# Eight scattered stores of residual rows, each given a second wait on the third chunk of the shared expert

**Trace summary.** How to read it: one execution, slowest core, us unless ns; L and a number is a source line. 1 busy time by engine, 2 the same in 40 slices (tenths; PEclk the granted TensorE clock), 3 DMA queues, 4 the chain that set the end, 5 groups by cost and what they waited for, 6 DMA issues and landing times. The chain is left out here.

```text
span 925.6 us, 12487 instructions
## 1 busy us (share of the span) xinstructions
PE 879.3 (95%) x4660; PEld 511.6 (55%) x4660; DVE 547.3 (59%) x1113; ACT 343.7 (37%) x472; POOL 564.6 (61%) x366
## 2 busy tenths in 40 slices
PE   6999699999999999999999999999899988998995
PEld 2555355545555545555555555544578877875442
DVE  2898557677657667747667747746644611214553
ACT  2245145444435434525444525543242202112332
POOL 0455188898896898887898878895101371103444
PEclk9999899999999999999999999999799998999998
DMA  7112400000001000001000001040399120043320
GB/s 273 34 51 85 137 1 1 23 1 1 1 1 46 24 1 1 1 1 46 23 1 1 1 1 46 1 156 4 95 314 366 49 79 18 17 137 120 121 81 24
DMA packets 44392, 55.18 MB, mean 60 GB/s; under 512 B 3624, under 2 KB 35376, under 8 KB 44336
## 3 DMA queue, kind: packets, MB, share of 16 engines
q1 hardware_dynamic: 38384, 46.56, 15.6%
q0 software_dynamic: 2688, 6.31, 1.9%
q10 hardware_dynamic: 3264, 1.57, 0.6%
HBM read 36.58 MB, written 18.89 MB: 60 GB/s over the span
## 5 line engine op out<-in xcount | busy, mean ns | idle before, releaser
L607 POOL TENSOR_TENSOR accG<-accG,probs 128x1024 f32<-128x1024 f32 (+1 forms) x170 | 405.4, 2384 | 38.2 <-ACT probs L630 23.2
L630 ACT ACTIVATE probs<-st 128x1024 f32<-128x1024 f32 (+1 forms) x208 | 212.9, 1026 | 202.9 <-PE st L794 198.1
L674 DVE TENSOR_REDUCE mxp<-mx 128x1 f32<-128x512 f32 x360 | 231.8, 686 | 60.2 <-PE mx L780 54.6
L816 PE MATMUL av<-probs,V 128*64 128x512 f32 (+1 forms) x832 | 191.7, 598 | 0.0
L780 PE MATMUL mx<-K_hi,Q_hi 64*128 64x512 f32 (+1 forms) x480 | 137.8, 380 | 0.0
L794 PE MATMUL st<-Q_hi,K_hi 64*128 64x512 f32 (+1 forms) x416 | 113.1, 446 | 0.9 <-ACT probs L630 0.9
L816 PEld LDWEIGHTS av<-probs,V 128*64 128x64 f32 (+1 forms) x832 | 55.5, 136 | 105.7 <-issue 83.9
L780 PEld LDWEIGHTS mx<-K_hi,Q_hi 64*128 64x128 f32 x480 | 73.9, 184 | 51.8 <-issue 26.8
L794 PE MATMUL st<-M,ones_r 64*128 64x512 f32 (+1 forms) x416 | 100.8, 391 | 0.0
L794 PE MATMUL st<-Q_hi,K_lo 64*128 64x512 f32 (+1 forms) x416 | 96.6, 392 | 0.0
L794 PE MATMUL st<-Q_lo,K_hi 64*128 64x512 f32 (+1 forms) x416 | 94.5, 394 | 0.0
(11 more groups left out here) (241 smaller groups left out, 1207.7 us busy)
## 6 DMA issues: line engine op xcount, KB each, us to landing
w_gate_up<-in_gate_up SPq DMA_DIRECT2D x4, 2048.0 KB, 19.0
w_down<-in_down SPq DMA_DIRECT2D x2, 2048.0 KB, 14.8
scratch_sorted_x<-zero SPq DMA_DIRECT2D x6, 514.0 KB, 8.8
xs<-scratch_sorted_x SPq DMA_DIRECT2D x24, 128.5 KB, 2.5
scratch_base<-zero SPq DMA_DIRECT2D x6, 512.0 KB, 8.0
base<-scratch_base SPq DMA_DIRECT2D x24, 128.0 KB, 2.0
xT<-in_xT SPq DMA_DIRECT2D x4, 512.0 KB, 7.2
xring<-in_x SPq DMA_DIRECT2D x4, 512.0 KB, 8.6
```

The costliest lines, as they stand in the source:

```text
L607: pool.tensor_tensor(total[0:r], so_far[0:r], probs[0:r, place(S, t)], ALU.add).then_inc(g_add, 1)
L630: act.activation(probs[0:r, place(S, t)], st[g % 2][0:r, :], ACT.Exp, scale=DH ** -0.5).then_inc(a_probs, 1)
L674: dve.tensor_reduce(mxp[:, F % 2, h * QT + i, j:j + 1], mx[h][:, 0:kn], AX.X, ALU.max).then_inc(v_mx, 1)
L816: mm = pe.matmul(av[h * DH:(h + 1) * DH, :], V[0:r, t, (2 * p + h) * DH:(2 * p + h + 1) * DH], probs[0:r, place(S, t), h * QC:(h + 1) * QC ...
```

**Old kernel.**

| | before |
|---|---|
| median of 3 runs | 925.53 us |
| profiled execution | 927.47 us |
| span of its profile | 925.6 us |
| mean granted TensorE clock | 0.979 |
| TensorE busy | 879.3 us (95%) |
| VectorE busy | 547.3 us (59%) |
| ScalarE busy | 343.7 us (37%) |
| GpSimd busy | 564.6 us (61%) |
| software DMA queue | 2688 packets, 6.31 MB, 1.9% of 16 engines |
| indirect stores of the changed line | 12, of 967 to 972 ns, starting at 755.5 to 795.1 us |

**Reference program.**

```python
logits = hidden @ router_w.T
top_vals, top_idx = jax.lax.top_k(logits, 1)
scores = sigmoid(scatter(-inf, top_idx, top_vals))
routed_in = hidden[None] * scores.T[:, :, None]
gate, up = split(einsum('nth,nhf->ntf', routed_in, gate_up_proj), 2)
routed_out = einsum('ntf,nfh->nth', up * silu(gate), down_proj)
shared = silu(hidden @ shared_gate_w.T) * (hidden @ shared_up_w.T) @ shared_down_w.T
out = layernorm(hidden + shared + routed_out.sum(axis=0))
```

**Modification.** Ahead of each of the first eight indirect stores into `sorted_base` (`QT` is 4, `FK` is 8), GpSimd also waits until `p_gu` has reached 16 + t. Store 0 waits for the end of the second chunk's units, and stores 1 to 7 for units one to seven of the third chunk. The other four stores of this loop keep their one wait.

```diff
             pool.wait_ge(d_bzero, 16 * ((ETILES + ZT - 1) // ZT))
             for t in range(TILES - QT):
                 pool.wait_ge(v_base, t + 1)
+                if t < 2 * QT:
+                    pool.wait_ge(p_gu, 2 * FK + t)
                 pool.indirect_dma_start(mem["sorted_base"][:, :], bass.IndirectOffsetOnAxis(pos[:, t:t + 1], 0),
                                         x2[:, t], None).then_inc(mem["d_base"], 16)
```

**Outcome.** Change in run time: -0.48%.

The changed kernel takes 919.74 us, the median of 7 runs (919.39 to 921.66), against 925.47 us for the kernel before (7 runs, 922.59 to 927.11). The ratio is 0.9952, with a 95% interval of 0.994 to 0.9964: faster by 0.48%, and clear of noise. (This ratio is not the quotient of the two medians, which would be 0.9938.) The profiled execution took 919.39 us with a span of 917.6 us at a mean clock of 0.985, against 927.47 us, 925.6 us and 0.979 before.

What follows compares the result with a forecast made beforehand. TensorE was taken as the chain from the third chunk's start to its end. Savings of 4 us of pause and 1.5 us of clock, 5.5 us in all, from 925.5 gave 920.0 us, between 916.0 and 926.3.

Steps and rivals of the forecast that it cites:

- the likeliest case: Whole kernel: faster by over 0.5%, given a chance of 0.56.
- The pause would shrink from 5.85 to between 0.7 and 2.9 us: TensorE's idle time at the third chunk's start: Silu resumes between 760.7 and 762.8, likeliest saving 4 us.
- the sum: Start of the third chunk: 4 us of pause and 1.5 us of clock saved, 5.5 us in all.
- The half clock behind it: TensorE after the pause: clock 0.50 for 4 us costs 1.9 us, of which 1.5 us would be saved.
- the first term: TensorE's pause at the start of the third chunk: 4 us saved.
- the second: TensorE's lowered clock after the pause in the third chunk: 1.5 us saved.
- the dense run of scatters holds ScalarE's instruction stream up: Third chunk's start: back-to-back scatters hold up ScalarE, so the third unit's Silu begins some 7 us late.
- This feedback: Third chunk, changed kernel: if ScalarE still hangs, TensorE and then the scatters stop, which frees ScalarE.
- The later stores cost nothing: The eighth scatter moves to about 770, well ahead of the ninth at 784.79; nothing later is delayed.
- the spread stores would disturb several units: Third chunk: spread scatters disturb ScalarE, clock falls more than once, about 930 us; slower by over 0.5% had chance 0.06.
- Nor did the pause stay: Third chunk: pause unrelated to the scatters' density, time stays at 925.5 us; within 0.5% had chance 0.38.

**Why the prediction was right in time and where its mechanism was not.**

**The main cause.** In the kernel before, GpSimd issues sixteen scattered stores in a row, one each 1.27 us: eight of the scaled inputs and then the eight that the change touches. Some ten microseconds into such a row TensorE's signals of finished work start to arrive late. In the third chunk of the shared expert this reached 7.2 us: ScalarE learned that late that a unit of twelve matmuls was finished, so the unit's PSUM banks came free late, and TensorE stood still for 5.85 us and then ran for four microseconds at half clock. The change breaks the row after its eleventh scatter by a gap of 2.51 us. The third unit's signal was due at the same place of the row in both kernels, 13.3 and 13.5 us after its start, and came 7.2 us late before and 2.1 us late after; so the scatters that are issued after a signal is due hold it back as well. With the eight stores left out altogether the kernel took 918.32 us, with one such gap and nothing else of the change 919.13 us, against 925.67 us for the kernel before on that chip.

**The time.** 920.0 us was predicted, and 919.74 us measured; the saving was put at 5.5 us, and the medians differ by 5.7 us. The ratio of 0.9952 comes to 4.4 us (3.3 to 5.6 by its interval), just short of the half per cent that the likeliest case named.

**The pause would shrink from 5.85 to between 0.7 and 2.9 us.** It was 0.73 us, the short end: 5.1 us saved where the sum had 4.

**The half clock behind it would cost less, by 1.5 of 1.9 us.** It went altogether, as the granted clock stayed at 1.00 from 755 to 781, the short pause included. The two terms come to 7.0 us, more than the 5.5 of the sum. The end of the stage agrees: the ninth store, which waits for VectorE's first addition behind the chunk, started 8.3 us earlier (776.47 in place of 784.79), and 1.3 us of this was there before the change acts (the chunk's first Silu came at 751.68 in place of 752.98). Over the whole span the two traces differ by 8.0 us. So the first term was put 1.1 us too small and the second 0.4 us. The timed executions moved less than the traces; the profiled execution of the kernel before (927.47 us) was slower than all seven timed ones (927.11 at most). That the total was hit so nearly is in part luck.

**The step that failed: "the dense run of scatters holds ScalarE's instruction stream up".** The dense run is the cause, but what it holds up is TensorE's signal, not ScalarE. In the changed kernel GpSimd waits for the same counter of TensorE, and for the late unit both engines were let go together, the store 0.73 us after the Silu as in the units where nothing is late. ScalarE's own signal was not held up: in the kernel before, VectorE started 0.63 us after the start of the late Silu (765.78 to 766.41), as it does after one on time. And with all eight stores moved behind the chunk, it was VectorE that got TensorE's signal 2.6 us late, through another counter. Hints stood in the trace of before: the fourth unit's Silu was late too, with ScalarE idle for 1.62 us ahead of it, and behind an earlier row of eight scatters VectorE got a signal of TensorE 0.9 us late. The Trainium skill, page "SBUF — State Buffer", section "Who interferes with whom", states that a DMA does not contend with a compute engine; by that rule the matmuls should run on unhindered beside the scatters. The trace agrees as far as starts go: with the row of scatters begun eight microseconds later, TensorE was busy for 13.00 of 13 us in the midst of it (755 to 768), at clock 1.00. What the scatters reached was the arrival of its signals.

**If ScalarE hangs, TensorE stops, the scatters stop, and ScalarE comes free.** This feedback was foreseen, for the wrong engine, and not needed in full. The fourth store waited for the late third unit and so made the gap itself, sooner than the prediction had it: it let that store go at 759.30 and put the gap at the fifth. The row was broken by the wait on TensorE before TensorE had stopped.

**The later stores cost nothing.** The eighth started at 770.13, forecast at about 770, and the ninth waited for VectorE's addition, as before.

**The rivals.** That the spread stores would disturb several units and bring 930 us did not happen: the last five Silus are on time. Nor did the pause stay, as it would have done if it had nothing to do with the scatters.

**What stays open.** With half the bytes per store the signal was 7.7 us late as before (926.46 us, one run), so the bytes of these stores are out, though not the number of stores. With a small copy ahead of each of the eight stores, so that one comes each 1.69 us, the delay drains (917.84 us, one run); whether the lower rate or the work in between does it was not separated. Whether the issuing of the stores or their landing signals hold TensorE's signals back was not tried. Nor is it shown whether its results are late or only the signals. One trace speaks for the signals: with the row of scatters held until the chunk's first unit was done, TensorE had started all twelve matmuls of its next unit (772.02 to 774.69) before the signal of the unit ahead of it arrived (775.63).

**What to carry to other kernels.**

When several engines wait idle for one engine whose rows say that it is done, compare when they are let go: if all wake together, the signal was late, not the one that woke. Compare also a signal of another engine in the same stretch: here ScalarE's was on time, so only TensorE's were held up. Look then for a long unbroken row of indirect stores from GpSimd. Break the row, or slow it a little with work that GpSimd has to do anyway: a gap of 2.5 us after eleven scatters, or one store per 1.69 us in place of 1.27 us, took the pause away nearly or altogether, the second without a wait on another engine's progress.

**What the runs showed of the hardware.**

- A row of indirect stores (128 rows each, 0.97 us to issue and 0.30 us apart) delays TensorE's completion signals that fall due some ten microseconds or more after its start: by 0.7 to 0.9 us behind a row of eight, by 2.1 to 2.6 us behind eleven, by 7.2 us in a row of sixteen. The signal that was 7.2 us late and the one that was 2.1 us late were due at the same place of the row, so later scatters hold a signal too that is already due. With the row begun eight microseconds later, the first four signals, up to 7.6 us into it, were on time, and the next three, due from 10.4 us on, were late by 0.17, 4.4 and 6.6 us.
- ScalarE's signals to VectorE were on time in the same stretch: 0.63 to 0.64 us from the start of a Silu to VectorE's next instruction, whether or not that Silu was late.
- After a gap of 2.57 us the next five dense stores delayed nothing.
- Halving the bytes of the second eight stores did not shorten the delay (7.7 us); one store per 1.69 us, with a small copy between, let it drain from 1.0 us to zero in two units.
- After a pause of 5.85 us TensorE's granted clock was 0.50 (1.2 GHz) for the next four microseconds; after one of 0.73 us it stayed at 1.00. With the row begun eight microseconds later it stayed at 1.00 after a pause of 3.06 us, and was 0.66 and then 0.50 in the four microseconds after a second pause of 2.00 us.
